# Linear attention in a 1-core fp32 layer kernel: the running state as block-diagonal 128x128 matrices

### What is the reference?

```python
qs = q * (sink_in / normal)[..., None]
vs = v * src_comp[..., None]
kv = jnp.cumsum(jnp.einsum('bhld,bhlm->bhldm', k, vs), axis=2)   # running sum of k outer v, per head
x = jnp.einsum('bhld,bhldm->bhlm', qs, kv) * sink_alloc[..., None]
```

### Which lines change?

The sum of updates is kept raw, in 32x32 blocks with all four quarters, and added up straight from PSUM (`summed`). A second VectorE operation multiplies it by `same_head`, a 128x128 mask, while it repeats each 32-wide block four times, which gives one block-diagonal 128x128 matrix for each half of the heads. TensorE multiplies that by `qs` with 2 matmuls of 128x128. `same_head` moves out of a room shared with other tiles; the table `own_head` and the reduction that made it go.

```diff
-        state, sttmp = s1("state", [P, KT, 2 * DH]), s1("sttmp", [P, KT, 2 * DH])
-        own_head = s1("own_head", [P, 2 * DH])
+        summed, state = s1("summed", [P, KT, 2 * DH]), s1("state", [P, KT, P])
+        same_head = s1("same_head", [P, P])
...
                     apart(pe)
                     for m in range(KT):
-                        for j in range(HPT // 2):
-                            rows = slice(32 * j, 32 * j + 32)
-                            nc.tensor.matmul(pm[rows, chunk(m)], state[rows, m, :], qs[rows, m, chunk(c)],
-                                             start=(m == 0), stop=False, skip_group_check=True)
+                        nc.tensor.matmul(pm[:, chunk(m)], state[:, m, :], qs[:, m, chunk(c)], start=(m == 0), stop=False,
+                                         skip_group_check=True)
...
-                make(nc.vector.tensor_reduce(own_head[:], same_head[:].rearrange("p (j n) -> p n j", n=2 * DH), AX_X,
-                                             ALU.add))
-                dve.sem_inc(carry_tables_made, 1)
...
                 ev["upd"].wait(dve, g, c + 1)
-                nc.vector.tensor_tensor(sttmp[:], ps0[:, 0:KT * 2 * DH].rearrange("p (m n) -> p m n", m=KT),
-                                        own_head[:].unsqueeze(1).broadcast_to([P, KT, 2 * DH]), ALU.mult)\
-                    .then_inc(S["sttmp"], 1)
-                ev["sttmp"].wait(dve, g, c + 1)
+                own = ps0[:, 0:KT * 2 * DH].rearrange("p (m n) -> p m n", m=KT)
                 if half == 0 and c == 0:
-                    nc.vector.tensor_copy(state[:], sttmp[:]).then_inc(S["st"], 1)
+                    nc.vector.tensor_copy(summed[:], own).then_inc(S["summed"], 1)
                 else:
-                    nc.vector.tensor_tensor(state[:], state[:], sttmp[:], ALU.add).then_inc(S["st"], 1)
+                    nc.vector.tensor_tensor(summed[:], summed[:], own, ALU.add).then_inc(S["summed"], 1)
+                ev["summed"].wait(dve, g, c + 1)
+                nc.vector.tensor_tensor(
+                    state[:].rearrange("p m (j n) -> p m j n", n=2 * DH),
+                    summed[:].unsqueeze(2).broadcast_to([P, KT, HPT // 2, 2 * DH]),
+                    same_head[:].rearrange("p (j n) -> p j n", n=2 * DH).unsqueeze(1)
+                    .broadcast_to([P, KT, HPT // 2, 2 * DH]), ALU.mult).then_inc(S["st"], 1)
```

More of the change, by code:

```diff
@@ L78 @@
 LAST_PERIODS = G + 1
-EARLY_ROOM, DOWN_ROOM = 904, 3170
+EARLY_ROOM, DOWN_ROOM = 904, 2882
 class Event:
@@ L104 @@
     "clip": 1, "exps": 2, "cum": 1, "al0": 1, "csum": 1, "csr": 1, "comp": 1, "s3": 1, "bc3": 4, "qp": 2, "kp": 2,
-    "qm0": KT, "qm1": KT, "kt": NC, "ktc": NC, "s": 4 * NC, "sm": 4 * NC, "av": NC, "upd": NC, "sttmp": NC,
+    "qm0": KT, "qm1": KT, "kt": NC, "ktc": NC, "s": 4 * NC, "sm": 4 * NC, "av": NC, "upd": NC, "summed": NC,
     "st": NC, "xatc": NC, "wo": NC, "xb": 1, "xe": 1, "r1": NC, "bs1": NC, "ba1": NC, "ve1": NC, "rs1": NC, "mr1": NC, "n1": NC,
@@ L373, in build @@
         begin_room = hg[:].rearrange("p c d -> p (c d)")
-        row_is, below, same_head = (begin_room[:, n * P:(n + 1) * P] for n in range(3))
+        row_is, below = (begin_room[:, n * P:(n + 1) * P] for n in range(2))
         count_up = r1[:].rearrange("p c d -> p (c d)")
@@ L709, in share1 @@
                 ev["cz"].wait(pe, g, 1)
-                ev["sttmp"].wait(pe, g - 1, 2)
+                ev["summed"].wait(pe, g - 1, 2)
                 ev["r1"].wait(pe, g - 1, 2)
@@ L737, in share2 @@
                 ev["s3"].wait(pe, g, 1)
-                ev["sttmp"].wait(pe, g - 1, NC)
+                ev["summed"].wait(pe, g - 1, NC)
                 ev["r1"].wait(pe, g - 1, NC)
@@ L758, in pairs @@
                     ev["cons"].wait_if_any(pe, g + 1, 1)
-                ev["sttmp"].wait(pe, g, c)
+                ev["summed"].wait(pe, g, c)
                 ev["r1"].wait(pe, g, c)
@@ L927, in turn_rows @@
                     ev["r1"].wait(pe, G - 1, NC)
-                    ev["sttmp"].wait(pe, G - 1, NC)
+                    ev["summed"].wait(pe, G - 1, NC)
                     ev["sm"].wait(pe, G - 1, 4 * NC)
@@ L1318, in scaled_h @@
                 if g == 0 and c == 0:
-                    pool.wait_ge(carry_tables_made, 2)
+                    pool.wait_ge(carry_tables_made, 1)
                 nc.gpsimd.tensor_tensor(hg[:, c % 2], n1[:, half, c], g1[:], ALU.mult).then_inc(S["hg"], 1)
```

### What does the profiler show before the change?

How to read it: one execution, slowest core, us unless ns; L and a number is a source line. 1 busy time by engine, 2 the same in 40 slices (tenths; PEclk the granted TensorE clock), 3 DMA queues, 4 the chain that set the end, 5 groups by cost and what they waited for, 6 DMA issues and landing times.

```text
span 834.1 us, 19413 instructions
## 1 busy us (share of the span) xinstructions
PE 787.0 (94%) x7164; PEld 594.0 (71%) x7164; DVE 574.3 (69%) x1340; ACT 309.8 (37%) x571; POOL 330.6 (40%) x433
## 2 busy tenths in 40 slices
PE   7988889999999999999999989988999999999994
PEld 4466767677677777767767867777997787777762
DVE  6978778798889888888898885684654334334432
ACT  2332412533533543443443423343214343334342
POOL 8211503241750651651561473473424333334434
PEclk9979999999999999999999999999999999999998
DMA  8899995100100100100000014493769988888850
GB/s 261 260 332 328 319 320 177 51 2 2 52 27 2 53 26 2 52 26 2 27 26 2 27 43 174 137 296 139 228 211 397 344 312 309 308 303 300 294 209 12
DMA packets 75196, 133.27 MB, mean 160 GB/s; under 512 B 5725, under 2 KB 54111, under 8 KB 75104
## 3 DMA queue, kind: packets, MB, share of 16 engines
q1 hardware_dynamic: 71936, 123.57, 44.3%
q0 software_dynamic: 3168, 8.46, 2.7%
HBM read 89.35 MB, written 42.93 MB: 159 GB/s over the span
## 4 chain that ended last, share of the span: by engine, by line
PE 87%; DVE 5%; issue 2%; ACT 2%; POOL 1%; DMA 0%; POOLq 0%; ACTq 0%; SPq 0%; DVEq 0%
PE bank L952 10%; PE bank L987 10%; PE bank L839 7%; PE bank L851 7%; PE bank L871 6%; PE bank L882 6%; PE bank L649 5%; PE bank L801 5%; PE bank L765 4%; PE bank L817 4%; PE bank L999 4%; PE bank L967 4%; PE bank L658 2%; PE bank L793 2%; PE bank L687 2%
## 5 line engine op out<-in xcount | busy, mean ns | idle before, releaser
L1302 POOL TENSOR_TENSOR rstd<-vare,minus_half 128x1 f32<-128x1 f32 x96 | 55.6, 582 | 269.2 <-DVE vare L1580 268.8
L952 PE MATMUL bank<-xsT,fc 128*128 128x128 f32 x800 | 94.2, 276 | 0.7 <-issue 0.7
L952 PEld LDWEIGHTS bank<-xsT,fc 128*128 128x128 f32 x800 | 91.7, 192 | 3.7 <-issue 3.4
L1571 DVE TENSOR_TENSOR sm<-bank,upto 128x512 f32<-128x512 f32 x128 | 79.4, 683 | 19.7 <-PE bank L765 19.7
L987 PE MATMUL bank<-pj,act 128*128 x336 | 76.1, 379 | 0.8 <-issue 0.8
L1163 ACT ACTIVATE relu<-bank 128x512 f32<-128x512 f32 x68 | 40.1, 595 | 86.8 <-PE bank L952 49.4
L839 PE MATMUL bank<-n1T,w1s 128*128 128x256 f32 x256 | 68.1, 389 | 2.9 <-ACT hT L1112 2.4
L871 PE MATMUL bank<-n1T,w1s 128*128 128x256 f32 x256 | 67.6, 387 | 1.3 <-ACT hT L1129 0.8
L987 PEld LDWEIGHTS bank<-pj,act 128*128 128x128 f32 x336 | 62.2, 190 | 8.6 <-issue 1.0
L851 PE MATMUL bank<-w2s,hT 128*128 128x256 f32 x256 | 65.8, 382 | 0.0
L1357 POOL TENSOR_TENSOR mrstd<-mvare,minus_half 128x1 f32<-128x1 f32 x34 | 19.3, 567 | 117.0 <-DVE mvare L1785 116.9
(11 more groups left out here) (267 smaller groups left out, 1633.9 us busy)
## 6 DMA issues: line engine op xcount, KB each, us to landing
routed_rows<-empty SPq DMA_DIRECT2D x64, 520.0 KB, 8.9
fc<-in_fc SPq DMA_DIRECT2D x31, 1024.0 KB
up_unit<-in_fc SPq DMA_DIRECT2D x24, 1024.0 KB
pj<-in_pj SPq DMA_DIRECT2D x8, 1024.0 KB
xrow<-in_fc SPq DMA_DIRECT2D x6, 1024.0 KB
x<-in_x SPq DMA_DIRECT2D x8, 512.0 KB, 4.0
xT<-in_xT SPq DMA_DIRECT2D x7, 512.0 KB, 5.6
xs<-routed_rows SPq DMA_DIRECT2D x25, 130.0 KB, 5.2
```

The costliest lines, as they stand in the source:

```text
L952: last = nc.tensor.matmul(h_bank[n][:, chunk(f)], fc[:, at, k, chunk(4 * n + f)], xsT[:, k, :], start=(k == 0), stop=(k == KT - 1))
L1302: nc.gpsimd.tensor_tensor(rstd[:, n, c], vare[:, n, c], minus_half[:], ALU.pow)\
L1571: nc.vector.tensor_tensor(sm[:, n], BANK4[n][:].rearrange("p (h t) -> p h t", h=4), upto[:].unsqueeze(1).broadcast_to([P, 4, P]), ALU.mult ...
```

### How long did it take before?

| | before |
|---|---|
| median of 3 runs | 836.02 us (835.92 to 842.9) |
| profiled execution, its own time | 835.9 us |
| its span in the profile | 834.1 us |
| TensorE matmul (PE) busy | 787.0 us, 94% |
| TensorE weight load (PEld) busy | 594.0 us, 71% |
| VectorE (DVE) busy | 574.3 us, 69% |
| ScalarE (ACT) busy | 309.8 us, 37% |
| GpSimd (POOL) busy | 330.6 us, 40% |
| state matmuls, line 793: records, first to last | 448, from 61.0 to 528.8 us |

### What was expected?

The prediction took TensorE to bound the kernel: -3.6 us there plus 0.6 us charged for VectorE gave -3 us, so 833.0 us, range 829.0 to 837.0, with chance 0.92 of staying within 1%.

### What happened to the run time?

New time over old: 0.9963, so close to no change.

The kernel with the change took 832.38 us (median of 22 runs, 828.13 to 834.39), the kernel before 835.50 us (median of 22 runs, 830.94 to 842.9): a ratio of 0.9963 with a 95% interval of 0.9947 to 0.9979, which is 3.1 us less (1.8 to 4.4).

What follows compares the result with a forecast made beforehand.

Steps and rivals of the forecast that it cites:

- only TensorE's time counts in full: Where the change acts, TensorE holds 87% of the chain of waits, VectorE 5%; only TensorE's time per chunk counts fully.
- a change from whole array to tiles loses about 0.10 us, and one remains: Ahead of the state block, going from whole array to tiles costs about 0.10 us; after, one remains ahead of the values.
- four whole-array records take 0.44 us: New state matmuls on TensorE: two 128-column records take 0.22 us, so four take 0.44 us.
- the forecast 3.6 us: TensorE's gain at the state block: 0.67 us becomes 0.54 us, 0.13 us less, 28 times.
- VectorE's second operation grows to 0.42 us, with 0.6 us of the extra reaching the end: VectorE's state operation grows from 0.226 to about 0.42 us, 6.3 us over 32 chunks; 0.6 us charged for the start.
- the sum of -3 us: Whole kernel: -3.6 us on TensorE plus 0.6 us charged for VectorE.
- The way to the other side: VectorE passes all its 6.3 us to masks and sums TensorE awaits; less 3.6 us, 838.7 us; no separate chance given.

### Why was the prediction right?

The kernel is 3.1 us faster (835.50 to 832.38 us) because TensorE, which holds 88% of the chain of waits, changes its tile shape once less at each of the 28 uses of the state. What shows it: from the start of the 128x128 group ahead of the state matmuls to the start of the values' matmuls, the 28 uses took 42.8 us before and 39.8 us after. In the trace before, the weight loads also paused ahead of all 28 state blocks (9.7 us in all), after ahead of 7 (2.0 us), and there they wait for a copy on ScalarE.

- **That only TensorE's time counts in full.** Right. With VectorE's new operations kept and TensorE's 8 small matmuls put back, the kernel took the time of the kernel before (-0.9 us, -2.8 to +1.0). With TensorE's new matmuls and VectorE's work cut back to its old price (the matrices are then mostly not renewed), it was 4.0 us faster (1.4 to 6.7), no more than the whole change within the interval. Two other engines do stand close behind TensorE, though. ScalarE's copy came into the way at 7 uses, as the third point says. The last of VectorE's four operations on the masked pairs, which the values' matmuls need, ended 0.02 to 0.07 us before they started at 15 uses before, and after at 14 of these it ends 0.01 to 0.10 us behind their start. The values' matmuls still take 0.90 us at these 14, so it costs nothing yet.
- **That a change from whole array to tiles loses about 0.10 us, and one remains.** Right. The 0.96 us from the start of the group ahead to the start of the state became 0.86 us, and the block with the remaining change behind it takes 0.54 us. Two other kernels show that it is the change of shape and not the number of matmuls. With 8 state matmuls in the shape of the values' tiles (128x32) the change stands ahead of the state instead of behind it, the two distances are 0.96 and 0.46 us, and the kernel was 5.0 us faster than before (2.5 to 7.5). With the matmuls of before in an order with two more changes at each use, it was 8.5 us slower (5.3 to 11.8); part of that was waiting for VectorE, but at the 9 uses without such a wait the state and values' matmuls took 1.75 us instead of 1.47 us. In that kernel the first half of the state matmuls, 8 records with a change behind them, took 0.35 us; the 16 records of before, with one change behind them, took 0.57 us. So 8 more records cost 0.22 us, the change 0.13 us, and the 16 small records by themselves 0.44 us, as much as the 4 whole-array ones. The Trainium skill, page "TensorEngine Tiling (Array Packing)", section "Key Properties", says that changing the tiling mode drains TensorE. This case's traces agree, with 0.10 us ahead of the state block and 0.14 us for each change that was put in.
- **That four whole-array records take 0.44 us.** Right at most uses: 0.54 us less the 0.10 us of the change. In 7 of the 28 uses the block takes 0.57 to 0.61 us; they are the 7 with a pause of the weight loads. In two of them the distance ahead did not shrink either (0.96 and 1.00 us). That makes most of the difference between the forecast 3.6 us and the measured 3.0 us: the gain on TensorE was over-sized by 0.6 us. At all 7 the state's first weight load starts 0.11 us after ScalarE's copy `ktok` has ended; before, the pause of the change of shape had covered that copy at most of them. The trace shows this; no run moved the copy.
- **That VectorE's second operation grows to 0.42 us, with 0.6 us of the extra reaching the end.** The first half is right, 0.425 us. The second was not seen: no engine is listed as waiting for the operation, and the kernel with VectorE's new work and TensorE's old matmuls leaves anything from a gain of 2.8 us to a loss of 1.0 us. So the sum of -3 us came out well partly because two small errors cancelled, 0.6 us too much on TensorE and up to 0.6 us too much on VectorE.
- **The way to the other side, all 6.3 us of VectorE passed on.** It did not happen: VectorE's busy time grew by 5.5 us, and its share of the chain stayed at 5%.

### What carries over to other kernels?

Where TensorE bounds a stage, count its changes of tile shape, not only its columns: two matmuls over the whole array that multiply many zeros can cost less than eight small ones, if their neighbour on one side has the same shape. Here either neighbour's shape did: the distances came to 39.8 us with the shape of the group ahead and to 39.7 us with that of the group behind. The price of a change can be read before anything is built: take the distance between the starts of two groups, and take off the time that the first group needs where a group of its own shape follows it. Then look at what the other engines deliver at that place, and how long before TensorE asks for it. Here a copy that had been done 0.27 us before its use became the wait at five uses, and an operation that had been done 0.02 to 0.07 us before its result was used leaves little for the next saving.

### What did the runs show of the hardware?

TensorE's granted clock differed between executions early on, whatever the kernel, and that moved single executions by more than the change is worth. The stretches of 6 us from 42 us on, before and after (length, PE busy and records, granted clock, DMA share, GB/s):

```profile
42.00:48.00 6.00, 5.01 (x36) 0.91 1.10 334
48.00:54.00 6.00, 6.00 (x68) 0.50 1.10 324
```

```profile
42.00:48.00 6.00, 5.01 (x48) 1.00 1.09 329
48.00:54.00 6.00, 5.40 (x90) 0.72 1.10 332
```

The timeline of PE for the 32 records of one column that run there, before and then after:

```profile
46.05 6.04 PE L701 MATMUL bank<-be1c,w1s 128*128 128x1 f32 x32
```

```profile
45.03 3.63 PE L701 MATMUL bank<-be1c,w1s 128*128 128x1 f32 x32
```

The clock fell to 0.50, its lower level of 1.2 GHz. In the profiled execution of before it did so about 0.9 us after these one-column matmuls had begun, in that of after only when they were over (1.00 up to 48 us, 0.93 from 48 to 49 us). The first use of the state starts at 61.0 us in the profile of before and at 57.1 us in that of after, which is the 4.0 us by which the two profiled spans differ beyond the change. It does not follow the change: from 48 to 54 us, the profile of the kernel with VectorE's new work and TensorE's old matmuls shows 0.50 too, and that of the kernel before with more changes of shape shows 0.72. The gain does not rest on it either: at a mean granted clock of 0.981 over the whole execution the kernel before took 837.8 and 838.5 us and the kernel after 833.5 to 834.1 us, at 0.988 they took 832.5 to 833.2 and 828.1 to 831.1 us; only at 0.983 do they overlap, 833.5 to 836.3 and 832.8 to 834.4 us. Two single profiles are therefore not to be compared by their spans when a few microseconds matter; the distances inside the stage that was changed, and medians of many runs, are.
